# The 102nd largest of 1024 values, searched in two lists of paired halves instead of one list

## The edit

The row of 1024 values is cut in two halves, and value i of the first half is paired with value i of the second. The greater of each pair goes to one list of 512, the lesser to another. The greater list is searched with 13 `max` and 12 `match_replace`, the lesser list, which can hold at most 51 of the top 102, with 7 and 6, all on 512 values, in place; the two lists take turns for 26 passes, then 12 passes on the greater list alone remain. At the end the rank-102 value is the greatest of the minima between the lists' sorted values, taken in opposite order, and the greater list's own value at rank 102. Both lists fill `zw`, which the search used before. The calls of `some` take more passes at a time, and tile 1 starts with 12 of its 38 passes instead of 8 of its 25. In group 2 the one search pass at the group's head is replaced by the two pairing instructions.

```diff
-TOP_OF = {2: (0, 7), 3: (7, 15), 0: (15, 23), 1: (23, N_TOP - 1)}
-TOP_FIRST = 8
+PAIR_ROUNDS = (TOPK // 2 + 7) // 8
+TOP_ORDER = []
+for _m in range(2 * ROUNDS - 1):
+    TOP_ORDER += [(_list, _m) for _list, _rounds in enumerate((ROUNDS, PAIR_ROUNDS)) if _m < 2 * _rounds - 1]
+TOP_SKIP = (TOPK - 1 - TOPK // 2) // 8 - 1
+TOP_PASSES = len(TOP_ORDER)
+N_TOP = TOP_PASSES + 3
+TOP_OF = {2: (0, 10), 3: (10, 23), 0: (23, 36), 1: (36, TOP_PASSES)}
+TOP_FIRST = 12
...
+            def l0_pairs(j):
+
+                reached(dve, z_hT, j, 1, 0)
+                reached(dve, z_sb, j, 2, 2)
+                for n, op in enumerate((ALU.max, ALU.min)):
+                    apart(dve)
+                    tt(zw[:, n * 512:(n + 1) * 512], z[:, 0:512], z[:, 512:1024], op).then_inc(z_pair, 1)
+
             def l0_top(j, steps):
 
                 for n in steps:
...
-                        dve.match_replace(out=zw, in_to_replace=top8[:, r % 2, :], in_values=src, imm_value=LOW).then_inc(z_top, 1)
+                    if m % 2:
+                        dve.match_replace(out=half, in_to_replace=top, in_values=half, imm_value=LOW).then_inc(z_top, 1)
                     else:
-                        apart(dve)
-                        dve.max(out=top8[:, r % 2, :], in_=src).then_inc(z_top, 1)
+                        dve.max(out=top, in_=half).then_inc(z_top, 1)
...
-                reached(dve, z_top, j, N_TOP, N_TOP - 1)
-                k = TOPK - 8 * (ROUNDS - 1) - 1
-                ts(thr[:], top8[:, (ROUNDS - 1) % 2, k:k + 1], 0.0, None, ALU.max).then_inc(z_top, 1)
+                greater, lesser = tops
+                n, k = TOPK // 2, TOPK - 8 * TOP_SKIP
+                reached(dve, z_top, j, N_TOP, TOP_PASSES)
+                tt(greater[:, k - 1 - n:k - 1], greater[:, k - 1 - n:k - 1], lesser[:, n - 1::-1], ALU.min).then_inc(z_top, 1)
+                reached(dve, z_top, j, N_TOP, TOP_PASSES + 1)
+                dve.tensor_reduce(thr[:], greater[:, k - 1 - n:k], AX.X, ALU.max).then_inc(z_top, 1)
+                reached(dve, z_top, j, N_TOP, TOP_PASSES + 2)
+                ts(thr[:], thr[:], 0.0, None, ALU.max).then_inc(z_top, 1)
...
-            for n in range(N_TOP - 1):
+            for n in range(2 * ROUNDS - 1):
                 one_hot(LUT + n)
-                l0_top(0, [n])
+                l0_top(0, range(n * TOP_PASSES // (2 * ROUNDS - 1), (n + 1) * TOP_PASSES // (2 * ROUNDS - 1)))
...
                 if part == 0:
+                    l0_pairs(1)
                     w_low(2)
-                l0_top(1, range(2 * part, 2 * part + 2))
+                l0_top(1, range(3 * part, 3 * part + 3))
...
-                if g == 2:
-                    some(1)
+                if g == 2 and tile2:
+                    l0_pairs(i + 2)
...
                 if nxt and g not in (0, 3):
                     next_rope()
-                    some(1)
+                    some(2)
                 if g == 0:
-                    some(1)
+                    some(2)
...
                 if nxt and g in (0, 3):
-                    some(1)
+                    some(2)
                     next_rope()
                 if g == 2 and tile1:
                     l0_norm(i + 1, 1)
                 if g >= 0:
-                    some(2)
+                    some(3)
...
-                some(2)
+                some(3)
```

More of the change, by code:

```diff
@@ L52 @@
 N_SOFT = 3
-N_TOP = 2 * ROUNDS
+PAIR_ROUNDS = (TOPK // 2 + 7) // 8
[5 more added lines that the diff above has]
+N_TOP = TOP_PASSES + 3
 LUT_PARTS = ((0, KD * INTER), (KD * INTER, KD * INTER), (2 * KD * INTER, KI * D))
@@ L151, in build @@
         x_part = sb("x_part", [P, 2, D], F16)
-        top8 = sb("top8", [P, 2, 8])
+        tops = [sb("top_greater", [P, 8 * (ROUNDS - TOP_SKIP)]), sb("top_lesser", [P, 8 * PAIR_ROUNDS])]
         thr = sb("thr", [P, 1])
@@ L309, in build @@
         z_top = sem("z_top")
+        z_pair = sem("z_pair")
         z_hid = sem("z_hid")
@@ L1103, in l0_top @@
                 for n in steps:
-                    r, strike = n // 2, n % 2
-                    if n == 0:
-                        reached(dve, z_sb, j, 2, 2)
-                    else:
[L1108 to L1112, removed]
-                        apart(dve)
-                        dve.match_replace(out=zw, in_to_replace=top8[:, r % 2, :], in_values=src, imm_value=LOW).then_inc(z_top, 1)
-                    else:
-                        apart(dve)
-                        dve.max(out=top8[:, r % 2, :], in_=src).then_inc(z_top, 1)
+                    which, m = TOP_ORDER[n]
@@ new lines, in l0_top @@
+                    half = zw[:, which * 512:(which + 1) * 512]
+                    r = max(0, m // 2 - TOP_SKIP) if which == 0 else m // 2
+                    top = tops[which][:, 8 * r:8 * r + 8]
+                    if m == 0:
+                        reached(dve, z_pair, j, 2, which + 1)
+                        reached(dve, z_top, j, N_TOP, 0)
+                    else:
+                        reached(dve, z_top, j, N_TOP, TOP_ORDER.index((which, m - 1)) + 1)
+                    apart(dve)
@@ L1288, in _ @@
                         l0_zsb(0)
+                        l0_pairs(0)
                     if s == 1:
@@ L1343, in _ @@
                     tt(down_scale, down_scale, sum_up, ALU.mult).then_inc(v_scale, 1)
-            one_hot(*range(LUT + N_TOP - 1, LUT + TOP0_AT))
+            one_hot(*range(LUT + 2 * ROUNDS - 1, LUT + TOP0_AT))
             w_low(0)
@@ L1360, in _ @@
             x_low(0)
-            l0_top(1, range(6, TOP_FIRST))
+            l0_top(1, range(9, TOP_FIRST))
             def renew(i, states, done):
```

## The program it belongs to

```python
z = x_flat @ ternary_quant(W_syn).T + b_syn
k = max(1, int(N * (1.0 - TARGET_SPARSITY)))
topv, _ = jax.lax.top_k(z, k)
thresh = topv[:, -1:]
hidden = jnp.where(z >= thresh, jax.nn.relu(z), 0.0)
out = hidden @ ternary_quant(W_out).T + b_out
```

## The kernel as it stood

| what | value |
|---|---|
| time, median of 3 runs | 1456.58 us (1456.38 to 1458.88) |
| time of the profiled execution | 1457.69 us |
| span of the profiled execution | 1455.7 us |
| PE busy, share of the span | 1371.1 us, 94% |
| DVE busy, share of the span | 1236.9 us, 85% |
| ACT busy | 642.1 us, 44% |
| POOL busy | 727.7 us, 50% |
| DVE `max` (L1117), all | 208 instructions, 253.9 us |
| DVE `match_replace` (L1114), all | 192 instructions, 231.9 us |

### One profiled run, no edit

One profiled execution on the slowest core, in us unless ns is written; L12 is line 12 of the kernel. 1 busy time (PEld: TensorE's weight loads), 2 busy tenths in 40 slices (PEclk: granted clock), 3 DMA queues, 4 the chain that ended last, 5 costly groups with the idle time before them and its releaser, 6 DMA issues.

```text
span 1455.7 us, 30486 instructions
## 1 busy us (share of the span) xinstructions
PE 1371.1 (94%) x10444; PEld 1000.2 (69%) x10444; DVE 1236.9 (85%) x1881; ACT 642.1 (44%) x1910; POOL 727.7 (50%) x839
## 2 busy tenths in 40 slices
PE   5777489999999999999999999999999999999996
PEld 3333257777777777777777777777777777777775
DVE  7799889989898989898998999898989989896441
ACT  4355644444444444444344443444444444444352
POOL 3002735554645455465555464545646555546454
PEclk9999799999999999999999999999999999999998
DMA  9050000000000000000000000000000000000000
GB/s 347 33 177 29 8 1 9 1 13 0 11 0 4 7 4 7 4 7 4 7 0 11 0 11 0 4 7 4 7 4 7 0 11 0 7 1 5 2 5 4
DMA packets 20305, 27.70 MB, mean 19 GB/s; under 512 B 2277, under 2 KB 18329, under 8 KB 19242
## 3 DMA queue, kind: packets, MB, share of 16 engines
q1 hardware_dynamic: 20266, 27.20, 5.4%
HBM read 23.00 MB, written 4.19 MB: 19 GB/s over the span
## 4 chain that ended last, share of the span: by engine, by line
PE 71%; DVE 13%; issue 6%; POOL 4%; ACT 3%; DMA 0%; DVEq 0%; POOLq 0%; SPq 0%; ACTq 0%
PE bank L501 63%; PE bank L655 3%; DVE zbuf L1114 2%; DVE top L1117 2%; PE bank L760 2%; DVE arena L1388 2%; POOL arena L1663 1%; ACT arena L850 1%; DVE norm L1146 1%; PE bank L524 1%; PE bank L674 1%; DVE arena L1229 1%; PE bank L679 1%; POOL norm L1562 1%; POOL norm L1564 1%
## 5 line engine op out<-in xcount | busy, mean ns | idle before, releaser
L850 ACT ACTIVATE arena<-bank 128x512 f32<-128x512 f32 (+3 forms) x400 | 229.6, 610 | 392.9 <-PE bank L760 306.9
L501 PE MATMUL bank<-arena 128*128 128x128 f32 (+3 forms) x3072 | 396.5, 284 | 3.1 <-ACT arena L850 3.0
L501 PEld LDWEIGHTS bank<-arena 128*128 128x128 f32 (+2 forms) x3072 | 328.4, 182 | 52.4 <-issue 28.6
L501 PE MATMUL bank<-w_f,x_f 128*128 128x512 f16 x1536 | 359.3, 382 | 4.6 <-ACT arena L850 3.5
L1117 DVE MAX8 top<-zbuf 128x8 f32<-128x1024 f32 x208 | 253.9, 1221 | 9.7 <-DVE zbuf L1114 2.3
L501 PEld LDWEIGHTS bank<-w_f,x_f 128*128 128x128 f16 x1536 | 142.2, 99 | 173.8 <-issue 16.0
L1114 DVE MATCH_REPLACE8 zbuf<-top,zbuf 128x1024 f32<-128x1024 f32 x192 | 231.9, 1208 | 0.0
L1651 POOL TENSOR_TENSOR arena<-arena 128x512 f32<-128x512 f32 x64 | 81.5, 1273 | 243.0 <-DVE arena L1388 242.4
L1633 POOL TENSOR_SCALAR small<-small 128x4 f32<-128x4 f32 x64 | 12.3, 193 | 269.9 <-ACT arena L1032 269.9
L1427 DVE RECIPROCAL arena<-csum 128x256 f32<-128x256 f32 x64 | 111.4, 1740 | 0.0
L1387 DVE TENSOR_TENSOR arena<-bank,rope_now 128x1024 f32<-128x1024 f32 x64 | 77.4, 1209 | 28.3 <-PE bank L501 27.1
(11 more groups left out here) (220 smaller groups left out, 2421.5 us busy)
## 6 DMA issues: line engine op xcount, KB each, us to landing
wo<-in_u SPq DMA_DIRECT2D x4, 512.0 KB, 5.5
x_in<-in_u SPq DMA_DIRECT2D x16, 128.0 KB, 2.0
w_f<-in_wqT SPq DMA_DIRECT2D x2, 1024.0 KB, 6.4
w_f<-in_wvT SPq DMA_DIRECT2D x2, 1024.0 KB, 10.5
xy_scratch<-wo SPq DMA_DIRECT2D x4, 512.0 KB, 10.9
wo<-in_woT SPq DMA_DIRECT2D x1, 2048.0 KB, 8.1
xy_in<-xy_scratch SPq DMA_DIRECT2D x16, 128.0 KB, 2.0
result<-x_in SPq DMA_DIRECT2D x16, 128.0 KB, 1.7
```

The source lines that it names most:

```text
L501: return pe.matmul(o, lhsT, rhs, start=start, stop=stop)
L850: return act.activation(o, i_, ACT.Copy, scale=scale)
```

## Timing with the edit

The kernel now needs 2.8% more time.

The changed kernel took 1495.97 us (median, 1493.82 to 1500.01), the kernel before 1456.48 us beside it. The ratio is 1.0277, with a 95% interval of 1.0264 to 1.0291: slower by about 39.5 us.

The account below looks back on a forecast made before the run. It took DVE's search to set the pace early and TensorE to bound the kernel from about 220 us; 3 to 6 us less at 211 us, less 1 or 2, made 4.5 us saved: 1452.2 us, range 1447.5 to 1457.

Parts of the forecast that it names:

- what DVE saves in the pipelined stage buys nothing: From about 220 us on TensorE sets the pace, busy 79.77 of 80 us, while DVE has room at 71.88.
- a search instruction on 512 values takes 0.68 us: Tile search on DVE: 0.68 us per pass on 512 values, against 1.22 or 1.21 us on 1024.
- a gain of 4.5 us ahead of 211 us shifts everything behind it: Search of tile 0 and end of tile 1's: 3 to 6 us less at 211 us, net 4.5 us.
- 3 us saved on tile 0 and 2.7 on tile 1: First-stage search: tile 0 from 31.4 to 29.2 us, nearer 3 with overlap; tile 1 saves 2, with overlap 2.7.
- 1 to 2 us in each for exposed waits: Tiles 0 and 1: last 12 passes on one list and calls of two or three lose 1 to 2 us each.
- 1 or 2 us where other engines take over: Taken off the gain at 211 us: 1 or 2 us for steps where PE or ScalarE take over.
- two more small instructions at the end of the search: End of a tile's search: they add some 0.5 us, counted for tiles 0 and 1.
- each call of two or three passes exposes waits of about 0.2 us: Search calls in tiles 0 and 1: waits of about 0.2 us, part of 1 to 2 us lost per tile.
- The strongest way to the other side: Search on DVE: 512-value passes cost nearly 0.8 us with waits, PE starts late, 1460 us; chance of slower 0.13.

## Review

### Why the prediction was wrong

The prediction was 1452.2 us, faster by 4; measured were 1495.97 us, slower by 39.5. The main cause is instruction fetch. VectorE's tile loop grew from 221 to 274 executed instructions and was pushed further back by a longer first stage. After each of the 12 branches back the first instruction of a tile came 4.4 us late (52.5 us in all), with two instruction fetches in the pause and 5 in a turn, where the kernel before has none from 350 to 1250 us. TensorE, busy 79.77 of 80 us before, lost 2.2 us of a usual tile by it, and 31 us over the whole loop (81.65 and 1065.6 us, against 79.50 and 1034.5 with the loop moved). With 32 instructions that do nothing added ahead of the loop, and the loop itself unchanged, the fetches in the loop and the stalls were gone and the kernel took 1461.95 us, against 1455.72 us of the kernel before beside it; with the loop written as straight code it took 1458.23 against 1455.95 us. Size alone doesn't bring the stall: the loop of the kernel before, brought to 269 executed instructions by 48 idle ones, had no fetch from 350 to 1250 us and took 1457.63 us. Why this place of the loop is the bad one is only estimated: by the places of its fetches (13, 136 and 259 executed instructions behind the branch) it lies over four blocks of 8 KB, and the moved one and the one with 269, by the edges from the straight form, over three.

Point by point:

- That what DVE saves in the pipelined stage buys nothing, as TensorE sets the pace: right as far as it goes, but it was taken to mean that nothing there could cost anything, and the sum has no term for that stage. This is the step that failed; the runs showed 39.2 us more over the 13 turns of the loop, 31.1 of them the stall. DVE had about 8 us of room in 80, but in the trace of before it is 27 pauses, the longest of 1.42 us, and a single pause of 4.4 us at one place was too much. From 700 to 780 us PE waited for no DVE instruction before; after, it waited 1.2 us behind L1444 there and 0.5 us behind L1145, and over the 12 turns 14.9 us behind L1444. DVE's total work fell by 37 us and the kernel got slower.
- That a search instruction on 512 values takes 0.68 us: right, 0.686 and 0.675 measured.
- That a gain of 4.5 us ahead of 211 us shifts everything behind it: of the right kind and near in size, the size in part by luck. The terms given for it don't add up to it: 3 us saved on tile 0 and 2.7 on tile 1, less 1 to 2 us in each for exposed waits, less 1 or 2 us where other engines take over, leave between a gain of 2.7 and a loss of 0.3 us. The long PE stretch that stood at 258.81 us before stands at 255.20 us after, 3.6 us earlier. With 16 idle instructions in the loop of the kernel before it stood at 256.97 us, so this start varies by some 2 us between executions; with the changed loop straight or moved it stood at 255.01 and 253.42 us.
- That two more small instructions at the end of the search, the minimum and the maximum, cost some 0.5 us: right for the first stage (0.2 us each), but the pipelined stage was left out. There the minimum took 0.63 us on 51 values and the maximum 0.21, and they stand directly ahead of the activations that TensorE waits for. With the stall out of the way and these two left out, which leaves out part of the computation, a tile took 78.92 instead of 79.50 us, and the kernel 1453.23 us. That is 8.7 us for them; that this time comes near the one predicted says nothing for the prediction.
- That each call of two or three passes exposes waits of about 0.2 us: true (0.2 us at the longest, 3.7 us in all ahead of `max` from 300 to 1300 us) and of little weight. When one wait was made to serve two passes, they came 68 times in place of 24, 10.4 us in all, and a tile took 79.68 us against 79.50 of the moved loop, so they aren't free in the pipelined stage either.
- The strongest way to the other side was named as longer passes (1460 us). The loss came by a way that no sum of durations has in it.

The account of a usual tile is: 78.86 us before; about 0.6 for the end of the search and nearly nothing else gives 79.50 without the stall; 2.2 for the stall gives 81.65. The account of the two profiled executions, which differ by 36.1 us (terms rounded): 3.6 us gained ahead of the loop, 31.1 lost in it by the stall and 8.1 by the rest (the 13 turns took 1026.4 us before, 1034.5 with the loop moved and 1065.6 changed), and 0.6 lost behind it.

### What to carry to other kernels

A loop's cost isn't only what its instructions do: when an edit adds instructions to a long loop of one engine, or ahead of it, look for a wait labelled "issue" at the first instruction of a turn and for packets on an instruction queue inside the loop. The cure can be as small as moving the loop by some idle instructions (32 here, 1461.95 us in place of 1495.97); straight code (1458.23 us), and a shorter loop by one wait for two passes (1465.56 us), did it here too. And room of an engine that is "off the path" can be room in many small pieces (8 us in 27 pauses here, the longest 1.42 us): sum it at the place where a pause would fall, and keep small instructions away from the last step before what the busiest engine waits for.

### What the hardware showed that was not expected

- A VectorE loop with 269 executed instructions ran 12 branches back without one instruction fetch, while one with 274 had 5 fetches of 8 KB in every turn (55 from 350 to 1250 us) and stalled 4.4 us each time; the same 274, placed 32 instructions later, had none.
- VectorE's loop written as straight code was fetched all the time, 20 packets of 8 KB from 300 to 1250 us, one per about 128 executed instructions, and the first instruction of a tile had no idle time ahead of it.
- The minimum of 51 pairs took 0.18 to 0.20 us in the first stage and 0.63 us (mean) in the loop, though it reads and writes the same few columns. In the straight form it took 0.375 us (median). The trace shows what it goes with: from 220 us on all 14 of the changed kernel start while GpSimd works on a product of two tiles (L1685), and they end 65 to 70 ns behind that instruction, whether they took 0.37, 0.53, 0.63 or 1.23 us. Once in the kernel with one wait for two passes it went otherwise: at 849.69 us the minimum started 0.02 us behind GpSimd's product (1.33 us), took 0.18 us and ended 1.12 us ahead of it. So it doesn't always last until GpSimd is done; why it mostly does, no run shows. Two of the places in the changed kernel:

```profile
780.81 1.27 POOL L1685 TENSOR_TENSOR arena<-arena 128x512 f32<-128x512 f32 x1 [1.98 <-ACT arena L857]
...
781.52 0.63 DVE L1139 TENSOR_TENSOR top_greater<-top_greater,top_lesser 128x51 f32<-128x51 f32 x1
...
863.72 1.27 POOL L1685 TENSOR_TENSOR arena<-arena 128x512 f32<-128x512 f32 x1 [1.98 <-ACT arena L857]
...
863.83 1.23 DVE L1139 TENSOR_TENSOR top_greater<-top_greater,top_lesser 128x51 f32<-128x51 f32 x1
```
